# A two-layer graph kernel: wider table products, aggregation signals by thirds, and one transposition moved

### Which function is being tuned?

```python
h = relu(layernorm(x))
# layer 0, for each of 4 heads: z = h @ W[hd].T, softmax over the edges of a node
e = leaky_relu(s_src[src] + s_dst[dst]);  alpha = softmax_by_dst(e)
x = x + concat(segment_sum(alpha[:, None] * z[src], dst))
h = relu(layernorm(x))
# layer 1: one table per edge type, a row of it for every edge
xt = einsum('ni,rio->rno', h, weight)          # 8 x 3125 x 256
out = segment_sum(xt[edge_type, dst], src)
x = x + relu(out + bias)
```

### What was edited?

Each quarter of the table is made by two products of 512 columns in place of four of 256. The aggregation gives a signal behind each third of its tiles, and GpSimd waits for a third ahead of the first gather that overwrites it; those that wait for a whole aggregation count three signals. In the last but one table the transposition of the last block stands between the third and the fourth quarter, and ScalarE normalises the last rows ahead of copying the third quarter.

```diff
--- before.py
+++ after.py
@@ -469,9 +469,11 @@
 
             pool.wait_ge(s_idx0, 1)
             for i, b in enumerate(ORDER):
-                if i >= 2:
-                    pool.wait_ge(s_agg, i - 1)
                 for k in range(tiles_in(b)):
+                    if i >= 2:
+                        for m, ks in enumerate(pieces(tiles_in(ORDER[i - 2]))):
+                            if k == ks.start or (k == ks.stop and m == 2):
+                                pool.wait_ge(s_agg, 3 * (i - 2) + m + 1)
                     q = b * T + k
                     pool.indirect_dma_start(
                         G[:, i % 2 * T + k, :], None, z_table,
@@ -751,7 +753,7 @@
 
             def bucket_onehot(i):
                 if i >= 2:
-                    dve.wait_ge(s_agg, i - 1)
+                    dve.wait_ge(s_agg, 3 * (i - 1))
                 n, at = tiles_in(ORDER[i]), i % 2 * T
                 onehots(iota_ps if i else iota[:, :], lof0, ORDER[i] * T, O[:, at:at + n, :], n).then_inc(s_O, 1)
 
@@ -910,7 +912,7 @@
 
             def finish_bucket(i):
                 b = ORDER[i]
-                dve.wait_ge(s_agg, i + 1)
+                dve.wait_ge(s_agg, 3 * (i + 1))
                 num = bank[0][:, 0:MW]
                 own(V.tensor_scalar(rden[:, :], num[:, D:MW], 1e-9, None, ALU.max))
                 own(V.reciprocal(rden[:, :], rden[:, :]))
@@ -1151,9 +1153,10 @@
             copy_hT1(i - 1)
             copy_xt(i - 1, 0, 2)
             deviation1(i)
-            copy_xt(i - 1, 2, 4)
             next_h(i)
+            copy_xt(i - 1, 2, 3)
             copy_hT1(i)
+            copy_xt(i - 1, 3, 4)
             copy_xt(i, 0, 4)
             act.wait_ge(s_bias, 16)
             n = 2 * R
@@ -1352,9 +1355,10 @@
                     pe.wait_ge(s_msg, 3 * i + m + 1)
                     for k in range(ks.start, ks.stop):
                         last = T_.matmul(bank[0][:, 0:MW], O[:, at + k, :], G[:, at + k, 0:MW], start=(k == 0), stop=(k == n - 1))
+                        if k == ks.stop - 1:
+                            last.then_inc(s_agg, 1)
                         if k in ranks_behind:
                             rank(1, RANK_CUTS[i] + ranks_behind.index(k))
-                last.then_inc(s_agg, 1)
                 if i < 2:
                     for b in range(RANK_CUTS[i] + len(ranks_behind), RANK_CUTS[i + 1]):
                         rank(1, b)
@@ -1367,16 +1371,17 @@
                     last = T_.transpose(bank[4][:, j * P:(j + 1) * P], hn[:, i % 2, j * P:(j + 1) * P], ident[:, :])
                 last.then_inc(s_hT1, 1)
 
-            def layer1_table(i):
+            def layer1_table(i, turn_behind=None):
                 pe.wait_ge(s_hT1c, i + 1)
                 for c in range(4):
                     if i * 4 + c >= 2:
                         pe.wait_ge(s_xtc, i * 4 + c - 1)
-                    for q in range(2):
-                        for j in range(2):
-                            last = T_.matmul(bank[XB[c % 2]][:, q * D:(q + 1) * D], hT[:, i % 2, j, :], w1s[:, j, 2 * c + q, :],
-                                             start=(j == 0), stop=(j == 1))
+                    for j in range(2):
+                        last = T_.matmul(bank[XB[c % 2]][:, :], hT[:, i % 2, j, :],
+                                         w1s[:, j, 2 * c:2 * c + 2, :].rearrange("p r o -> p (r o)"), start=(j == 0), stop=(j == 1))
                     last.then_inc(s_xt, 1)
+                    if c == turn_behind:
+                        turn_h1(i + 1)
 
             def columns(n0, n1):
                 for n in range(n0, n1):
@@ -1408,8 +1413,7 @@
                     layer1_table(i - 1)
             aggregate(NB - 1, [])
             turn_h1(NB - 2)
-            layer1_table(NB - 2)
-            turn_h1(NB - 1)
+            layer1_table(NB - 2, turn_behind=2)
             layer1_table(NB - 1)
```

### What does the profiler show before the change?

The page is one execution under the profiler, slowest core; times in us unless marked ns, Lnnn a source line. Parts: engine busy times, 40 slices in busy tenths (PEclk is TensorE's granted clock), DMA queues, the critical chain, the costliest instruction groups (busy, mean ns, idle before and its releaser), DMA issues.

```text
span 1169.4 us, 21371 instructions
## 1 busy us (share of the span) xinstructions
PE 911.7 (78%) x4573; PEld 672.1 (57%) x4573; DVE 852.8 (73%) x2428; ACT 467.9 (40%) x979; POOL 797.7 (68%) x841
## 2 busy tenths in 40 slices
PE   7946999999999999999996767767665655655552
PEld 6624777777777777777774445444444434444431
DVE  6756899899899898998972877877785544444434
ACT  4800467667676676676654333333320000000000
POOL 1267577777777777777732777777777777777770
PEclk9957899999999999999998888888887787678776
DMA  6464456556556556566432333333333333333355
GB/s 192 132 219 107 139 163 190 190 163 206 174 167 212 163 187 194 164 191 188 144 123 100 110 108 106 109 106 107 110 105 110 110 107 110 109 108 111 107 100 132
DMA packets 63435, 165.90 MB, mean 142 GB/s; under 512 B 16470, under 2 KB 30134, under 8 KB 60216
## 3 DMA queue, kind: packets, MB, share of 16 engines
q0 software_dynamic: 39984, 110.85, 34.2%
q1 hardware_dynamic: 20392, 51.65, 12.6%
q10 hardware_dynamic: 2944, 2.17, 0.6%
HBM read 131.70 MB, written 33.30 MB: 141 GB/s over the span
## 4 chain that ended last, share of the span: by engine, by line
POOL 54%; issue 19%; PE 13%; DMA 5%; DVE 4%; SPq 3%; ACT 2%; DVEq 0%; POOLq 0%; ACTq 0%
POOL G L476 27%; POOL G L491 26%; PE bank L1354 4%; PE bank L1377 3%; DMA G<-xt_table,idx 3%; PE bank L1441 2%; SPq L338 2%; DMA G<-z_table,idx 1%; PE bank L1187 1%; DVE pos L601 1%; ACT Hs L1027 1%; PE bank L1219 1%; ACT hn L1054 1%; SPq L335 1%; DVE xs L1011 1%
## 5 line engine op out<-in xcount | busy, mean ns | idle before, releaser
L476 POOL DMA_INDIRECT G<-z_table,idx x416 | 400.5, 963 | 136.9 <-issue 129.7
L491 POOL DMA_INDIRECT G<-xt_table,idx x406 | 384.2, 946 | 160.5 <-issue 118.9
L1441 PE MATMUL bank<-G,scratch 128*128 128x256 f32 x812 | 306.8, 507 | 182.1 <-DMA G<-xt_table,idx 159.9
L1441 PEld LDWEIGHTS bank<-G,scratch 128*128 128x128 f32 x812 | 179.5, 248 | 242.4 <-issue 123.5
L989 DVE TENSOR_TENSOR U<-U,bank 128x256 f32 x416 | 174.2, 419 | 190.7 <-PE bank L1441 178.0
L1354 PE MATMUL bank<-G,scratch 128*128 128x260 f32 x832 | 193.9, 391 | 20.3 <-DVE G L904 20.0
L618 DVE TENSOR_SCALAR Ls<-iota,plo,dig 125x128 f16<-125x128 f16 x800 | 187.2, 336 | 23.2 <-PE bank L1260 23.2
L1027 ACT ACTIVATE Hs<-step,nphi 125x418 f16<-125x418 f16 (+1 forms) x400 | 189.3, 554 | 0.0
L1354 PEld LDWEIGHTS bank<-G,scratch 128*128 128x128 f32 x832 | 158.6, 193 | 49.7 <-issue 25.6
L1377 PE MATMUL bank<-U,hT 128*128 128x256 f32 x800 | 179.7, 384 | 1.5 <-ACT hT L1120 1.5
L1377 PEld LDWEIGHTS bank<-U,hT 128*128 128x128 f32 x800 | 152.8, 192 | 23.4 <-ACT hT L1120 1.4
(11 more groups left out here) (220 smaller groups left out, 508.3 us busy)
## 6 DMA issues: line engine op xcount, KB each, us to landing
xt_table<-U SPq DMA_DIRECT2D x24, 1024.0 KB, 5.2
X<-xt_table SPq DMA_DIRECT2D x832, 1.0 KB
rows<-lof_rows SPq DMA_DIRECT2D x23, 544.0 KB
X<-xt_table ACTq DMA_DIRECT2D x448, 1.0 KB
G<-z_table,idx POOLq DMA_INDIRECT x416
G<-xt_table,idx POOLq DMA_INDIRECT x406
z_table<-U SPq DMA_DIRECT2D x25, 132.0 KB, 1.7
xs<-in_x_dram SPq DMA_DIRECT2D x4, 768.0 KB, 10.7
```

What stands on the lines that cost most here:

```text
L476: pool.indirect_dma_start(G[:, i % 2 * T + k, :], None, z_table, bass.IndirectOffsetOnAxis(ap=idx0[:, q:q + 1], axis=0),).then_inc(s_g[i % ...
L491: pool.indirect_dma_start(G[:, t % (RB * K), 0:D], None, xt_table, bass.IndirectOffsetOnAxis(ap=idx1[:, t:t + 1], axis=0),).then_inc(s_g1[ ...
L1441: T_.matmul(bank[k % AB][:, 0:D], O[:, slot, :], messages1, start=True, stop=True).then_inc(s_agg1, 1)
```

### What were the times without the change?

| | |
|---|---|
| time, median of 3 | 1172.22 us (1171.83 to 1172.68) |
| profiled execution | 1171.34 us, its span 1169.4 us |
| TensorE busy | 911.7 us (78%), weight loads 672.1 us |
| VectorE busy | 852.8 us (73%) |
| ScalarE busy | 467.9 us (40%) |
| GpSimd busy | 797.7 us (68%) |
| first-layer gathers | 416, 400.5 us busy |
| second-layer gathers | 406, 384.2 us busy |
| table products | 800 passes, 179.7 us busy |

### What did the forecast say?

Ahead of the seam GpSimd and TensorE were taken as nearly equally full, behind it GpSimd's gathers set the pace. Earlier gathers 1.6, wide products 1.6 and the seam 1.5 sum to 4.7 us less: 1167.5 us, range 1164.8 to 1170.4.

### Did it help?

Change in run time: -0.30%.

The kernel with the change took 1168.95 us (median of 8, 1167.26 to 1170.48) beside 1172.56 us before (median of 8 as well; three of them made the 1172.22 us above): a ratio of 0.9970, 95% interval 0.9961 to 0.9979, so 3.5 us less, 2.5 to 4.6. Its profiled execution took 1169.59 us, with a span of 1167.8 us. The lines of the change moved: 476 is now 478 (first-layer gathers), 491 is 493 (second layer), 1354 is 1357 (aggregation), 1377 is 1380 (table), 1367 is 1371 (transposition).

What follows compares the result with a forecast made beforehand.

Steps and rivals of the forecast that it cites:

- The premise: Second layer: its gathers follow the seam at GpSimd's own pace, so only what is saved before their first issue counts.
- the wide products: First-layer tables on TensorE: half the passes save at most 0.17, likelier 0.07 us per table, about 1.6 us over 23 tables.
- the earlier gathers: Start of the steady stage: gathers run some 4.8 us earlier, but as TensorE is full too only about 1.6 us count.
- the moved transposition: At the seam: with the turn (0.45 us) inside the last but one table, the last begins some 1.5 us earlier.
- The fixed part of a pass: TensorE passes of 256 and 260 columns, 215.9 and 219.1 ns: 256 columns cost 205 ns, at most 11 ns are fixed.
- The row that was used: TensorE's idle time ahead of aggregations, 166 to 553 us, waiting for messages from the gathers: only 1.6 us in all.
- The way to the other side: GpSimd's issue: about 46 added waits of 0.15 us each lose 7 us, time about 1174.5 us; chance of slower 0.04.

### Why was the prediction right, and where two of its terms were wrong?

The forecast was 4.7 us less, 1167.5 us, from three terms: 1.6 us from gathers that start earlier, 1.6 from products of 512 columns, 1.5 from the transposition moved ahead of the last quarter. Measured were 3.5 us less (2.5 to 4.6), 1168.95 us, inside the range of 1164.8 to 1170.4. The premise held that only what is won ahead of the second layer counts: from its first gather to the end of the span it was 535.4 us before and 535.8 after. The direction was right; the make-up of the sum was not, and that it came near is in part luck: the 1.6 us of the wide products did not come, the earlier gathers gave about 1 us more than their 1.6 in the profiled execution, and a late store took 1.4 us back.

**The main cause** is in two parts of the change, and the third gave nothing that the runs resolve. GpSimd's gathers started earlier and set the pace of fewer blocks, and TensorE waited less between the last two tables. With the signals by thirds alone the kernel took 0.9983 of the time before, 2.0 us less; with the moved transposition alone 0.9983 as well, 2.0 us less; with both and the old products 0.9960, 4.7 us less (2.8 to 6.6); with the wide products alone 1.0000 (0.9992 to 1.0009).

**The wide products** were forecast to save 0.07 us per table. The fixed part of a pass, worked out as at most 11 ns from passes of 256 and 260 columns, is the term that was mis-sized: 32 passes of a table took 6.91 us and 16 wide ones 6.87, 0.04 us less, which makes the fixed part some 2.5 ns. The nine blocks from 2 to 11, in which TensorE set the pace, took 190.09 us before and 189.89 after, 0.02 us per block, and in the later ones, at GpSimd's pace, a shorter table wins nothing. What was halved, 77.4 us of weight loads, had been running beside the products: a load of 191 ns and a pass in a row would be over 400 ns, and the passes came every 215.9. The Trainium skill, "TensorE: Matmul & The Clock Gate", the table at its head, says that the engine's queue pulls weight loads ahead of products in flight; the trace agrees, since those 77.4 us of loads went and the products' own busy time fell by 2.2 us only, half of it in a first table that ran in part at a lower granted clock.

**The earlier gathers** were forecast to start 4.8 us earlier, and did: block 4's first gather (blocks are counted from 0) stood 7.89 us behind the start of block 2's aggregation before and 3.14 us after. That only 1.6 us of it would count was read from TensorE's idle time ahead of its aggregations, and this step failed. Before, blocks 2 to 11 took 21.12 us each and blocks 11 to 22 took 21.56, because the gathers' lead was used up by then: GpSimd needs 21.5 us for a block from the start, and VectorE's logits waited for gathers for 0.3 us up to 327 us of the span and for 8.3 us from there to 553. The eleven later blocks lost some 11 x 0.44 = 4.8 us to that pace, an estimate. The row that was used shows 1.6 us of it, since the wait is VectorE's, ahead of the logits, and since about half of the loss stands in the records as busy TensorE (20.71 us per block up to 11 and 20.93 behind it; the ends of its products are modelled). After the change GpSimd's pace sets in at block 18 and not at 11, and the eleven blocks took 21.34 us each, 2.5 us less in all. In three profiled executions without the signals they took 237.17 to 237.32 us together, in five with them 233.67 to 235.53.

That 2.7 us and not 4.8 came of it in the steady stage goes with a stop: ahead of gather 113, of 416, GpSimd stood still for 2.3 to 3.3 us in all five kernels with signals by thirds and in none of the three without. About half of the lead went there, which fits the size, but no run removes the stop. What GpSimd waited for is open; the profile names no releaser.

**The moved transposition** was sized rightly: 1.5 us forecast, and with it alone the last copy of the table ended 1.73 us sooner behind the last aggregation. In the whole change the gain in the profiled execution shrank to 0.4 us at the second layer's first gather, because the last store landed 3.46 us behind its issue in place of 2.08. Halving the table's instructions had moved a load of 16 KB of instructions onto that store, and 8 of the store's 128 packets ended up to 1.3 us behind the others. With 64 semaphore increments put in on TensorE, which do no work but move the loads, the store landed in 2.08 us and the second layer began 1.38 us sooner behind the last aggregation. The time of that kernel, a ratio of 0.9966 (0.9954 to 0.9978) against 0.9970 for the whole change, is too close to tell how many executions lose it.

The Trainium skill, "DMA: Bandwidth & Descriptors", section "Queues, rings and completion order", says that a DMA engine takes the queues that it has work for in turn, a packet at a time. The trace agrees as far as it goes: the eight late packets all ended behind the end of one 16 KB packet of another queue, which had run for 1.15 us; that they stood on the same engine is not in the records.

**The way to the other side** that was named, added waits that slow GpSimd's issue, did not come: the pause ahead of block 3's first gather is 0.30 us after, as between any two gathers, though there are more waits. Its price of 1174.5 us was also summed wrongly: 7 us lost less the 1.5 and 4.8 won gives 1172.9 us, and 1177.7 with the 4.8 not won.

### What carries over to other kernels?

Where two engines take nearly the same time for a block, compare the time of early and late blocks before asking who sets the pace: the slower one may set it only once the lead that it started with is used up, and the wait is read at the engine that first needs the data. Before making products fewer and wider, look whether the weight loads already run beside them; here they did, and nothing was won. A part that gains nothing can still move the loads of instructions, so look at the last transfer ahead of a seam again after such a change.

### What was not expected of the hardware?

- With one load of 16 KB of instructions, 1.15 us long, on a 256 KB store, 8 of its 128 packets ended up to 1.3 us behind the others; the store then landed in 3.46 us in place of 2.08.
- GpSimd stopped for 2.34 to 3.27 us ahead of the same gather, number 113, in five kernels of eight, with no releaser in the profile.
- With the signals by thirds alone TensorE's granted clock fell to its lower level within the last table of the profiled execution (a mean of 0.64 from 624 to 627 us), and the table took 8.88 us in place of 7.19; in the other seven kernels it was 1.00 through that table.
- 96 semaphore increments on TensorE outlasted a wait of 8.8 us: the first aggregation came at 86.96 us in place of 85.26.
